# Softmax numerators in four column groups, denominators from a VectorE sum, and a new order of the attention stage

### What is the reference?

```python
# part 1: non-local block, one head of 32 features
theta, phi, g = xf @ W_theta + b_theta, xf @ W_phi + b_phi, xf @ W_g + b_g
attn = softmax(theta @ phi.T)                  # 1024 x 1024
x = x + (attn @ g) @ W_out + b_out
# part 2: linear ("flow") attention of 8 heads on _ln(x), added to x
t = x + flow_attention(_ln(x)) @ W_proj.T + b_proj
# part 3: gated FFN; its weights are merged per batch from 8 experts by a mean gate
t = t + ffn(_ln(t))                            # 256 -> 1024 -> 256, then a layer norm
```

### Which lines change?

- Numerator products: `g_tok` has 32 columns. Tiles are taken in pairs, and the four products of a pair (two tiles, two halves) go to PSUM rows 0, 32, 64 and 96 onwards. `numer` gets four slots (two of them in `q_t`), and the steps of part 2 stand ahead of the products in the block.
- Denominators: `sum_numerators` adds the eight tiles of exponentials on VectorE into `x_t`, seven additions of 128x1024 for each batch, placed between the steps of part 2. Eight matmuls against a column of ones finish them, after the eight of W_out.
- `W_out` is loaded four times into 128 rows, so each output matmul sums two column groups. b_out is added to x by GpSimd (`bias_x`), 128x2048 for each batch.
- Order: the masked key-value product (`kv_t`) goes ahead of the update of x on VectorE; the statistics of part 1 are spread behind it; the next batch's input transposes wait for two updated tiles at a time; the scores end one tile earlier; `transpose_qk`, the projections on ScalarE and `layer_std` of part 1 are moved.

```diff
-        T_BANKS = (7, 4, 5, 6)
+        T_BANKS = (5, 6, 4, 7)
+        SCORE_TILES = TILES - 2
+        numer_slots = [numer[:, 0, :], numer[:, 1, :], q_t[:, 0, :], q_t[:, 1, :]]
+        numer_sum = x_t[:, 0, :]
 # --- GpSimd
-            with pool.Fori(0, B) as b:
+            def bias_x(b):
+                pool.wait_ge(t_loaded, b * 16 + 32)
+                nc.gpsimd.tensor_tensor(t2[:, b], t2[:, b], b_out_all[:].unsqueeze(1).broadcast_to([P, TILES, C]),
+                                        ALU.add).then_inc(x_biased, 1)
+            bias_x(0)
+            for b in range(B):
...
                 nc.gpsimd.tensor_tensor(t2[:, b], t2[:, b], b_proj_all[:].unsqueeze(1).broadcast_to([P, TILES, C]),
                                         ALU.add).then_inc(x1_biased, 1)
+                if b < B - 1:
+                    bias_x(b + 1)
 # --- ScalarE
-                        nc.scalar.activation(numer[:, u // 2 % 2, (u % 2) * HALF:(u % 2 + 1) * HALF], ps[:, u % 3, :],
+                        if u % 2 == 0 and u >= 8:
+                            act.wait_ge(summed, n * SUMS + max(1, u // 2 - 4))
+                        nc.scalar.activation(numer_slots[u // 2 % 4][:, (u % 2) * HALF:(u % 2 + 1) * HALF], ps[:, u % 3, :],
                                              ACT.Exp).then_inc(exp_done, 1)
...
-                    nc.scalar.activation(ao[0:FB + 1, :], ps[0:FB + 1, 3, :], ACT.Copy)
-                    nc.scalar.activation(ao[64:64 + FB + 1, :], ps[64:64 + FB + 1, 3, :], ACT.Copy).then_inc(ao_ready, 1)
+                    nc.scalar.activation(ao[:], ps[:, 3, :], ACT.Copy).then_inc(ao_ready, 1)
...
-                        next_transposed(f, 0, range(2))
-                    if one:
-                        layer_std(std1, mean_var1, mv1_ready, std1_ready, n + 1)
-                    if ahead:
-                        next_transposed(f, 0, range(2, 4))
+                        next_transposed(f, 0, range(4))
                     layer_std(std, mean_var, mv2_ready, std2_ready, b + 1)
                     if ahead:
-                        projection(f, 0)
+                        projection(f, 0, range(3))
                     round_transposed(xn_hi, xn2_t_ready, xn2_hi, 4, b)
                     if ahead:
+                        projection(f, 0, range(3, 5))
                         projection(f, 1)
                     for i in range(4):
+                        if one and i == 2:
+                            layer_std(std1, mean_var1, mv1_ready, std1_ready, n + 1)
 # --- VectorE
+            def sum_numerators(n, tiles):
+                for m in tiles:
+                    dve.wait_ge(exp_done, n * 2 * TILES + 2 * m + 2)
+                    if m > 1:
+                        dve.wait_ge(summed, n * SUMS + m - 1)
+                    nc.vector.tensor_tensor(numer_sum, numer_slots[m % 4], numer_slots[0] if m == 1 else numer_sum,
+                                            ALU.add).then_inc(summed, 1)
...
                     partner_sums(b)
+                    if one:
+                        sum_numerators(n, [1])
                     transposed_dots(b, 0)
+                    if one:
+                        sum_numerators(n, [2])
...             reciprocal of the sinks (L779)
+                        sum_numerators(n, [3])          # ahead of weighted (L783)
+                        sum_numerators(n, [4])          # ahead of partner_weighted
+                        sum_numerators(n, [5])          # ahead of transposed_dots(b, 1)
+                        sum_numerators(n, [6, 7])       # behind it
...
-                if one:
-                    dve_part1_x1(n, statistics_between=not two)
-                if one and two:
-                    statistics(t2, stats1, x1_done, range(3), n)
-                if two:
                     dve.wait_ge(kv_ready, b + 1)
...                 # kv_t
                 if one:
-                    step1(statistics(t2, stats1, x1_done, range(3 if two else TILES - 2, TILES), n))
+                    dve_part1_x1(n, statistics_between=not two)
+                if one and two:
+                    statistics(t2, stats1, x1_done, range(2), n)
...
-                    residues(xn_hi, xn_lo, xn2_hi, xn2_lo, 4, b)
+                    if one:
+                        statistics(t2, stats1, x1_done, range(2, 4), n)
+                    residues(xn_hi, xn_lo, xn2_hi, xn2_lo, 4, b, range(2))
+                    if one:
+                        step1(statistics(t2, stats1, x1_done, range(4, TILES), n))
+                    residues(xn_hi, xn_lo, xn2_hi, xn2_lo, 4, b, range(2, 4))
+                    if one:
+                        mean_variance(stats1, mean_var1, dve_step1, mv1_ready, n)
 # --- TensorE
-                for m in range(TILES + 1):
+                def weighted_values(k):
+                    pe.wait_ge(exp_done, n * 2 * TILES + 4 * k + 4)
+                    for half in range(2):
+                        for m in (2 * k, 2 * k + 1):
+                            rows = slice(64 * half + 32 * (m % 2), 64 * half + 32 * (m % 2) + FB)
+                            last = mm(ps[rows, 3, :], g_tok[:, m, :], numer_slots[m % 4][:, half * HALF:(half + 1) * HALF],
+                                      start=(k == 0), stop=(k == TILES // 2 - 1))
+                    return last
+                for m in range(TILES):
...                 # transposed scores of tile m, as before
                     if m in between:
                         between[m]()
+                    if m >= 2 and m % 2 == 0:
+                        weighted_values(m // 2 - 1)
+                weighted_values(TILES // 2 - 1).then_inc(av_ready, 1)
...
-                    if one and t >= 1:
-                        for u in range(2 * TILES * (t - 1) // (TILES - 1), 2 * TILES * t // (TILES - 1)):
+                    if one and 1 <= t <= SCORE_TILES:
+                        for u in range(2 * TILES * (t - 1) // SCORE_TILES, 2 * TILES * t // SCORE_TILES):
                             scores(n, u)
...             softmax_output: eight products with w_out_all over 64 rows, then
+                pe.wait_ge(summed, n * SUMS + SUMS)
+                for t in range(TILES):
+                    last = mm(ps[:, 6 + t // HT, t:t + 1], numer_sum[:, t * P:(t + 1) * P], ones32[:, 0:1],
+                              start=True, stop=True)
...             next_front
-                if not first:
-                    pe.wait_ge(x1_done, n * TILES + TILES)
                 for i in range(4):
+                    if not first:
+                        pe.wait_ge(x1_done, n * TILES + 2 * i + 2)
```

More of the change, by code:

```diff
@@ L109, in hybrid_kernel @@
         bias_tpg = sb("bias_tpg", [3 * FB, 1])
-        w_out_ext = sb("w_out_ext", [P, C + 1])
+        w_out_all = sb("w_out_all", [P, C])
+        b_out_all = sb("b_out_all", [P, C])
         max_pick = sb("max_pick", [P, TILES])
@@ L116, in hybrid_kernel @@
         g_t = sb("g_t", [P, N])
-        g_tok = sb("g_tok", [P, TILES, FB + 1])
+        g_tok = sb("g_tok", [P, TILES, FB])
         neg_halves = sb("neg_halves", [P, TILES, 2])
@@ L265, in hybrid_kernel @@
         IDENT_MADE = 2
-        W_OUT_CLEARED = 10
-        MASKS = 23
+        SUMS = TILES - 1
+        MASKS = 20
         @block.sync
@@ L284, in _ @@
                 sp.dma_start(gfc1_bias[:, c:c + 1], column(gfc1_b[c * P:(c + 1) * P])).then_inc(small_loaded, 16)
[L285 to L288, removed]
+            for lane in range(0, P, FB):
+                sp.dma_start(w_out_all[lane:lane + FB, :], w_out).then_inc(w_out_loaded, 16)
             for b in range(B):
                 if b:
-                    sp.wait_ge(t_loaded, 16 * b)
+                    sp.wait_ge(t_loaded, 16 * b + 16)
                     sp.wait_ge(xt_ready, 4 * b)
@@ L295, in _ @@
                 sp.dma_start(t2[:, b], x_tok[b]).then_inc(t_loaded, 16)
+                if not b:
+                    sp.dma_start(b_out_all[:], row(b_out).broadcast_to([P, C])).then_inc(t_loaded, 16)
             sp.wait_ge(xn1_t_ready, 4 * B)
@@ L428, in round_transposed, with projection @@
                                          ACT.Copy).then_inc(done, 1)
-            def projection(n, i):
+            def projection(n, i, pieces=range(5)):
                 half = slice(i * HALF, (i + 1) * HALF)
                 act.wait_ge(proj_ready, n * 2 + i + 1)
-                for rows, to, dst in ((G_ROWS, G_ROWS, g_t), (THETA_ROWS, THETA_ROWS, theta_stack),
-                                      (THETA_ROWS, PHI_ROWS, theta_stack), (PHI_ROWS, PHI_ROWS, phi_stack),
-                                      (PHI_ROWS, G_ROWS, phi_stack)):
+                for k in pieces:
+                    rows, to, dst = ((G_ROWS, G_ROWS, g_t), (THETA_ROWS, THETA_ROWS, theta_stack),
+                                     (THETA_ROWS, PHI_ROWS, theta_stack), (PHI_ROWS, PHI_ROWS, phi_stack),
+                                     (PHI_ROWS, G_ROWS, phi_stack))[k]
```

(74 more changed lines are left out.)

21 lines of the change are left out of this document (9 added, 12 removed).

### Where does the old version spend its time?

The page is one execution under the profiler, slowest core; times in us unless marked ns, Lnnn a source line. Parts: engine busy times, 40 slices in busy tenths (PEclk is TensorE's granted clock), DMA queues, the critical chain, the costliest instruction groups (busy, mean ns, idle before and its releaser), DMA issues.

```text
span 678.5 us, 10276 instructions
## 1 busy us (share of the span) xinstructions
PE 607.8 (90%) x3708; PEld 480.8 (71%) x3708; DVE 405.0 (60%) x1047; ACT 289.5 (43%) x530; POOL 92.5 (14%) x107
## 2 busy tenths in 40 slices
PE   4898799888989889898798878999999999999994
PEld 2435683566845767537686667999898988988994
DVE  2724652676543676518812574686739769778746
ACT  4254654338453374642265321000454444444541
POOL 4000200003000002000020000000534304413400
PEclk9577799989999799998899879999899999999998
DMA  6302000030000000000060005882000000000001
GB/s 206 138 1 87 39 1 0 1 125 0 0 0 0 0 0 1 1 0 1 1 251 0 1 1 190 304 288 87 1 1 0 33 31 17 14 31 31 0 32 62
DMA packets 11067, 33.55 MB, mean 49 GB/s; under 512 B 1966, under 2 KB 4499, under 8 KB 10012
## 3 DMA queue, kind: packets, MB, share of 16 engines
q1 hardware_dynamic: 9932, 32.91, 13.5%
q10 hardware_dynamic: 1104, 0.23, 0.2%
HBM read 28.94 MB, written 4.19 MB: 49 GB/s over the span
## 4 chain that ended last, share of the span: by engine, by line
issue 58%; PE 33%; POOL 4%; DVE 4%; ACT 1%; POOLq 0%; DVEq 0%; ACTq 0%
PE ps L1125 12%; PE ps L1419 10%; PE ps L1395 8%; POOL t L376 3%; DVE res L973 1%; PE ps L1404 1%; ACT h_f L574 1%; DVE xc_lo L936 1%; POOL head_pick L342 0%; PE ps L1452 0%; PE ps L1455 0%; DVE h_lo L1032 0%; DVE res L981 0%; DVE xc L1008 0%; DVE xc L1014 0%
## 5 line engine op out<-in xcount | busy, mean ns | idle before, releaser
L571 ACT ACTIVATE h_hi<-ps,b_now 128x512 fp32r<-128x512 f32 x64 | 44.1, 688 | 83.9 <-PE ps L1125 83.9
L1032 DVE TENSOR_TENSOR h_lo<-h_f,h_hi 128x512 fp32r<-128x512 f32 x64 | 46.0, 719 | 50.7 <-ACT h_f L574 50.7
L1419 PE MATMUL ps<-w_lo,h_hi 128*128 128x256 f32 x256 | 72.4, 283 | 0.0
L1419 PE MATMUL ps<-w_hi,h_lo 128*128 128x256 f32 x256 | 72.4, 283 | 0.0
L1419 PE MATMUL ps<-w_hi,h_hi 128*128 128x256 f32 x256 | 72.2, 282 | 0.0
L389 POOL TENSOR_TENSOR xb<-xc,b_now 128x256 f32<-128x256 f32 x32 | 37.5, 1200 | 162.9 <-DVE xc L886 96.8
L1395 PE MATMUL ps<-gate_pick,tv_ring 128*128 128x128 f32 x512 | 57.4, 275 | 0.9 <-DVE idle L873 0.9
L1395 PEld LDWEIGHTS ps<-gate_pick,tv_ring 128*128 128x128 f32 x512 | 57.2, 192 | 0.9 <-DVE idle L873 0.9
L708 DVE TENSOR_REDUCE neg_halves<-ps 128x1 f32<-128x512 f32 x64 | 40.3, 683 | 25.6 <-PE ps L1147 25.6
L1125 PE MATMUL ps<-xc_hi,w_hi 128*128 128x512 f32 x128 | 53.0, 414 | 2.4 <-DVE xc_lo L936 2.4
L1125 PE MATMUL ps<-xc_lo,w_hi 128*128 128x512 f32 x128 | 51.0, 399 | 0.0
(11 more groups left out here) (212 smaller groups left out, 1229.9 us busy)
## 6 DMA issues: line engine op xcount, KB each, us to landing
tv_ring<-in_L_ffn_tv_W_dram SPq DMA_DIRECT2D x16, 1024.0 KB, 5.0
xin<-in_x_dram SPq DMA_DIRECT2D x4, 1024.0 KB, 4.8
t<-in_x_dram SPq DMA_DIRECT2D x4, 1024.0 KB, 6.8
out_dram<-res SPq DMA_DIRECT2D x7, 512.0 KB, 2.7
w_rows<-in_L_ffn_W_dram SPq DMA_DIRECT2D x2, 1024.0 KB
stage<-in_L_attn_W_qkv_dram SPq DMA_DIRECT2D x1, 768.0 KB
out_dram<-xc SPq DMA_DIRECT2D x2, 256.0 KB, 2.3
stage<-in_L_attn_W_proj_dram SPq DMA_DIRECT2D x1, 256.0 KB
```

What stands on the lines that cost most here:

```text
L571: nc.scalar.activation(h_hi[:, j, :], ps[:, j % 2, :], ACT.Relu, bias=b1_now[:, half, j:j + 1])
L1032: nc.vector.tensor_tensor(h_lo[:, j, :], h_f32[:, j % 2, :], h_hi[:, j, :].bitcast(F32), ALU.subtract).then_inc(h_split, 1)
L1419: last = mm(ps[:, 4 + 2 * half + i // 2, (i % 2) * C:(i % 2 + 1) * C], hs[:, j, tok], ws[:, j, :], start=(j == 0 and k == 0 and i % 2 == 0 ...
```

### What were the times without the change?

| quantity | value |
|---|---|
| time, median of 3 runs | 680.77 us (677.55 to 682.44) |
| time of the profiled execution | 680.23 us |
| its span | 678.5 us |
| granted TensorE clock, mean | 0.946 of full speed |
| TensorE (PE) busy | 607.8 us, 90% |
| VectorE (DVE) busy | 405.0 us, 60% |
| ScalarE (ACT) busy | 289.5 us, 43% |
| GpSimd (POOL) busy | 92.5 us, 14% |

### Faster or slower?

Change in run time: -3.0%.

The changed kernel takes 660.75 us (median of 4 runs, 659.32 to 662.15); the kernel before took 681.61 us in the same comparison (677.55 to 685.5). The ratio is 0.9695, with a 95% interval from 0.9633 to 0.9756: faster by 3.05%. The profiled execution took 660.71 us, with a span of 659.0 us and a mean granted clock of 0.953.

What follows compares the result with a forecast made beforehand. TensorE was taken to set the pace in the softmax block. The terms 10 + 7 + 3 - 2 + 1 = 19 us took 680.8 us to about 662 us, range 651 to 673.

Steps and rivals of the forecast that it cites:

- Products in half the time: Numerator products in the softmax block: 16 per batch fall from 7.9 to 3.9 us, 16 us over four batches.
- What the mixed blocks give back: Softmax block, three mixed batches: VectorE sums delay two hand-offs by about 1 us each, 5 to 6 us back.
- 10 us for this part: Softmax block: 16 us saved on numerator products, less 5 to 6 us given back, leaves about 10 us.
- Part 3, which the forecast took as untouched: The kernel's Part 3: the change was said to leave it untouched, with no time gained or lost.
- The single copy of ao and the cheaper start: One copy of ao instead of two, and a cheaper start: about 1 us gained together.
- GpSimd's additions: Additions on GpSimd: said to lie off the path, with no time counted for them.
- kv_t, 7 us: VectorE makes kv_t ahead of the update of x: most of 8.5 us of waiting goes, say 7 us.
- The waits for qk_t and theta_stack, 3 us: Waits of 3.7 and 2.7 us behind qk_t and theta_stack: about 3 us of them goes.
- The first batch, 4 us kept: Softmax block of the first batch, which has no part 2: it keeps its full 4 us saving.
- The late normalized input, minus 2 us: Part 1 statistics end later, so the next batch's normalized input may come up to 1 us late: minus 2 us.
- The order was put at 8 to 9 us: Order changes: 7 us from kv_t, 3 us from qk_t and theta_stack, minus 2 us for late normalized input.
- The other way that the forecast named, 685 us: Sums delay steps 6 us a batch, late statistics cost 3 us: near 685 us; chance of over 1% slower 0.04.

### Why was the prediction right, and which of its terms were off?

The forecast was 662 us (651 to 673), 19 us less; measured were 660.75 us, ratio 0.9695 (0.9633 to 0.9756), some 20 us less. The main cause is twofold. The new order, above all kv_t ahead of the update of x on VectorE, gives 10.1 us (ratio 0.9852) when it is made alone. Numerator products in four column groups, with the sums on VectorE, give 7.5 us alone (0.9890). In the changed kernel, putting the update of x ahead of kv_t again costs 11.6 us, and computing the numerator products in two column groups again costs 13.5 us. (These are differences of ratios to the kernel before; as plain differences the last two are 14.6 and 16.8 us.)

A pass below is one round of the pipelined loop; three of them are mixed, with part 2 of one batch and part 1 of the next.

Products in half the time: right. The forecast took 0.24 us for each instead of 0.49, from a neighbouring matmul that already ran in four groups, and 4 us a batch. In the trace after, four products take 1.00 us where two took 0.99. Going back to two groups lengthened the softmax block by 4.4 us in the first batch and by 3.6 us in each mixed pass. The Trainium skill, "TensorE: Matmul & The Clock Gate", Part 3 (packing small matmuls), says that several small matmuls run at once in tiles of the array; here the trace agrees, with twice as many products in the same microsecond.

What the mixed blocks give back: right in size, half wrong in place. The forecast put 5 to 6 us back, at hand-offs where sums of 1.2 us delay steps of part 2. With the groups and sums but without the new order, a mixed block is 2.1 us shorter (22.6 to 20.5), so 1.9 of 4.0 us come back, 5.7 us in three. But with the sums cut to 8 of 1024 columns the block of the changed kernel shrinks by 1.0 us only, and the steps of part 2 wait 0.15 to 0.31 us for VectorE and not 1.2 us. The trace puts another 1.0 us on a wait for the last exponentials: the last pair of tiles is multiplied at once, and no product of an earlier tile is left to fill the time. No run took that wait away. Two terms were also missing. The output stage grew by 0.9 us a pass (2.8 to 3.7 us), since the denominators are now eight matmuls over 128 rows behind the output products. And Part 3, which the forecast took as untouched, ran 3.2 to 4.6 us longer in all six kernels that have sums on VectorE than in the kernel before (266.8 us), at a lower granted clock and for a reason that stays open. The forecast had 10 us for this part; alone it measured 7.5.

The single copy of ao and the cheaper start, 1 us: the copy alone bears it out, as TensorE's wait for ao fell from 2.2 to 0.8 us in all. GpSimd's additions lie off the path, as forecast: up to 400 us no engine is listed as waiting for them.

kv_t, 7 us: too small. The wait, 3.4 us in the second mixed pass, went in full, and the forecast left out what follows it: with half the clock granted, the next products took 5.3 us instead of 3.2. With the update of x ahead of kv_t again the wait was 3.2 us in each of three passes, and they lost 2.9, 5.6 and 5.1 us, as the clock fell behind two of the waits and not behind the first.

The waits for qk_t and theta_stack, 3 us: they went, but not the time. In the second mixed pass TensorE reaches the softmax block 1.8 us earlier (29.8 to 28.0 us) and waits 1.67 us there for ScalarE, which has to load its table for the exponentials first:

```profile
181.43 0.69 ACT L455 ACTIVATE qk_t<-ps,eps_flow 128x512 f32<-128x512 f32 x1
181.99 0.21 ACT L455 ACTIVATION_READ_ACCUMULATOR qk_t<-ps,eps_flow 128x1 f32 x1
182.22 1.28 ACT L512 ACT_TABLE_LOAD   x1
183.52 2.07 ACT L512 ACTIVATE numer<-ps 128x512 f32<-128x512 f32 x4
```

This wait comes with the order: it is 1.65 us with the order alone and 0.60 us with the groups and sums alone. It is why the mixed block of the changed kernel is only 0.5 us shorter than before (22.6 to 22.1 us), although the groups and sums alone shorten it by 2.1 us; with the order alone it grows to 24.0 us.

The first batch, 4 us kept: its block gave more, and less arrived. From the first transposed scores to the output product it took 19.5 us before and 13.9 us after, 5.6 us less; a part of that is the clock, since the first two groups of products before took 1.9 and 1.6 us instead of 0.99. But the first mixed pass begins only 3.7 us earlier (71.2 to 67.5 us): the order moves a wait for all projected rows (`stack_hi`) ahead of the transposes that open a pass, and TensorE waits 7.2 us there in the first one, where it waited 5.1 us for the normalized input before. With the groups and sums alone that pass begins at 64.1 us, with the order alone at 72.3 us, so the loss belongs to the order.

```profile
PE ps L1159 <- ACT phi_stack L448: 7.2, 1, 7.2
```

The late normalized input, minus 2 us: too small by more than half. TensorE waits 2.2 and 2.3 us at the end of the first two mixed passes, and behind the wait the clock falls to 0.57 and 0.56, so that the transposes that open the next pass take 3.3 us instead of 1.9 us. That is some 7 us in two passes of this execution. The opening transposes of the third mixed pass, first before, then after:

```profile
252.82 1.91 PE L1115 MATMUL ps<-ident,xn 128*128 128x128 f32 x16
```

```profile
238.53 3.32 PE L1159 MATMUL ps<-ident,xn 128*128 128x128 f32 x16 [2.29 <-DVE xn L700]
```

The forecast named the later statistics as the reason; that is one part of it. The variance is ready at 233.4 us, but ScalarE works through projections and two gate activations before it takes the square root of it (std) at 236.43 us, so that VectorE idles for 3.38 us:

```profile
232.83 0.54 DVE L649 BATCH_NORM_AGGREGATE mean_var<-stats 128x2 f32<-128x6 f32 x7
236.76 0.20 DVE L697 RECIPROCAL rstd<-std 128x8 f32<-128x8 f32 x1 [3.38 <-ACT std L431]
```

With that root taken two activations earlier the longest wait went from 2.3 to 0.9 us. The kernel's time was 660.03 us, 0.7 us less or, by the ratio, 4.4 us, which the noise does not tell from nothing.

The total came out right in part by luck, because errors of opposite sign met. The order was put at 8 to 9 us and measured 10.1 alone: the clock behind kv_t was left out, and so was most of what the late input takes back. It also cut TensorE's wait for the rounding rest of the second layer norm's output (xn_lo) from 5.6 to 2.1 us, a term that the forecast did not have. Groups and sums were put at 10 to 11 and measured 7.5. And in the profiled executions the two parts help each other, which the forecast did not have either: up to Part 3 they save 10.0 and 9.6 us alone and 23.3 us together. With the groups and sums alone the third mixed pass grows from 87.0 to 89.8 us, since the wait for kv_t there grows from 1.8 to 3.6 us and the attention products behind it take 10.2 us instead of 7.2; the order takes this wait away. These are single executions, and the medians (17.6 us for the two alone, 20.8 for both) do not resolve the difference.

The other way that the forecast named, 685 us, did not come about; by its own figures (6 us of delays in each of three mixed batches against 16 us saved, and 9 of the 10 us of order lost) it comes to about 682 us, with no price for the rest.

### What carries over to other kernels?

Halving a small product's time pays where it stands in series with the engine it feeds, even if TensorE shows idle time nearby: count the chain, not the slack. A wait of TensorE of some 3 us cost 2.9, 5.6 and 5.1 us in three passes of one kernel, since the clock may be down behind it; look first at what the releasing engine does ahead of the awaited instruction, and move that behind it. A change that saves time ahead of such a wait can hand its gain over to the wait, so remove the wait first. Whatever is moved has to go somewhere: look for the next instruction that needs it, and for the order of every engine in between, here a square root of 0.3 us on ScalarE that waited 3 us in its queue.

### What did the runs show of the hardware?

- Three waits of the same length, 3.2 us, at the same place of three passes of one kernel: behind the first the granted clock stayed at 1.00 and the next products took 2.7 us, behind the second it was 0.50 and they took 5.3 us, and behind the third it fell only later, with attention products of 8.8 us instead of 7.2.
- Four float32 products of 512 columns with 32 weight columns each, in four column groups, took 1.00 us at full clock; in two column groups the same four took 1.84 us (203.80 to 205.64 us in the kernel with two groups).
- In the profiled executions the same instructions of Part 3 took 266.7 and 266.8 us in two kernels and 270.0 to 271.4 us in six others, with a granted clock of 1.00 in their first 10 us in the two and 0.66 to 0.83 in the six.
- The kernel before varies from 678.62 to 686.03 us on one chip; its mean granted clock was 0.948 in the fastest and 0.938 in the slowest of these runs, though a run at 0.950 took 680.26 us.
- ScalarE's table load took 1.28 us, and the first exponential began 1.30 us after the load did. The Trainium skill, "ScalarE: Activation LUTs", What ACT_TABLE_LOAD costs, gives 1283 ns for the load and some 1380 ns for a drain beside it; the trace agrees with the first and shows no time for the second.
